# Filler rows written from two queues and a second set of result buffers in a grouped-expert kernel

## The diff under test

Of ACT's four filler groups the first stays, in the turn of pair 1, with its four fillers. The other twelve are issued by SP, two behind the loads of each of the pairs 4 to 9, with a register load for four places in every second of these turns. The results get sixteen tiles in place of eight: groups with an even number use `ty`, groups with an odd one use eight pieces of three tensors that nothing reads any longer (x1T, w_out and the shared expert's sw13). So ACT waits for the scatter of eight pairs ago, and each of the sixteen tiles has a semaphore; SP's waits for scatters count each of them half as often. The core of the diff:

```diff
@@ -283,6 +283,13 @@
         taT_hi = sb("taT_hi", [P, 2, 2, P], F32R)
         taT_lo = sb("taT_lo", [P, 2, 2, P], F32R)
+        more_ty = ([x1T[:, c, n * D:(n + 1) * D] for c in range(DC) for n in range(2)] + [w_out[:, c, :] for c in range(DC)]
+                   + [sw13[:, c, :] for c in range(DC)])
+
+        def result(q, u):
+
+            return more_ty[u] if q else ty[:, u, :]
+
         row_last = sb("row_last", [P, TT, TOPK, ROW])
         later = row_last[:, :, :, :].rearrange("p t k r -> p (t k r)")
         ob = [later[:, 0:TT * D].rearrange("p (t d) -> p t d", d=D), xtok[:, :, :]]
@@ -329,7 +336,7 @@
             sem(n) for n in ("t_xhi", "t_xlo", "t_sl", "t_a", "t_ahi", "t_alo", "t_yc", "t_goes", "t_tail"))
         ld_w13 = [sem(f"ld_w13_{n}") for n in range(NPART)]
         ld_w2, lo_made = sem("ld_w2"), sem("lo_made")
-        res_out = [sem(f"res_out{u}") for u in range(UNROLL)]
+        res_out = [sem(f"res_out{u}") for u in range(2 * UNROLL)]
         ld_last = [sem(f"ld_last{t}") for t in range(TT)]
         f_add, f_root, f_ob, end_stored = (sem(n) for n in ("f_add", "f_root", "f_ob", "end_stored"))
         end_mv, end_root, end_rstd, end_nmr = (sem(n) for n in ("end_mv", "end_root", "end_rstd", "end_nmr"))
@@ -349,7 +356,7 @@
         CONV_DONE = (3, 4, 7, 8)
         SUMS = ((2, 3), (7, 6))
-        PAD_TURNS = 4
+        PAD_ACT, PAD_STEP = 4, 4
         LAST_B = TURN_B + 1
         END_B = B - 1
         ACC_STORED = (B // 2 - 1, B // 2 - 1)
@@ -580,6 +587,18 @@
                 for u in (2 * j, 2 * j + 1):
                     sp.dma_start(xt[:, u, :], rows_d[bass.ds(first_row[u], P), :]).then_inc(ld_xt[u], 16)
+                if isinstance(g, int) and 0 <= g - 1 and PAD_ACT + 2 * ((g - 1) * PAIRS + j) < E:
+                    pads(PAD_ACT + 2 * ((g - 1) * PAIRS + j))
+
+            def pads(e):
+
+                if e == PAD_ACT:
+                    sp.wait_ge(pad_made, 1)
+                if e % PAD_STEP == 0:
+                    pad_at[:] = load_several(sp, pad_row[0:1, e:e + PAD_STEP], PAD_STEP, f"pad{e}", NROWS - P)
+                for n in (e, e + 1):
+                    to, zeros = rows_d[bass.ds(pad_at[n % PAD_STEP], P), :], io["c_pad"][n * P:(n + 1) * P, :]
+                    sp.dma_start(*(rows.rearrange("(a p) r -> a (p r)", a=16) for rows in (to, zeros))).then_inc(padded, 16)
             def between(g):
                 if g == 2:
@@ -598,8 +617,9 @@
                         for n in range(2):
                             sp.wait_ge(stored[n], 16 * ACC_STORED[n])
                     if b in (0,) + CUTS:
-                        for n in range(UNROLL):
-                            sp.wait_ge(res_out[n], 16 * (most_tiles(min(c for c in CUTS if c > b)) // UNROLL))
+                        turns = most_tiles(min(c for c in CUTS if c > b)) // UNROLL
+                        for n in range(2 * UNROLL):
+                            sp.wait_ge(res_out[n], 16 * ((turns + 1 - n // UNROLL) // 2))
                 if u % 2:
                     load_part(b, token_tile(b, u // 2))
@@ -619,8 +639,8 @@
             def end():
-                for n in range(UNROLL):
-                    sp.wait_ge(res_out[n], 16 * NTURN)
+                for n in range(2 * UNROLL):
+                    sp.wait_ge(res_out[n], 16 * ((NTURN + 1 - n // UNROLL) // 2))
                 for t in range(TT):
                     at = (END_B * L + t * P) * PARTS
                     sp.dma_start(yb_end[t].rearrange("p (k d) -> p k d", k=TOPK),
@@ -764,8 +784,8 @@
                         pool.indirect_dma_start(
                             out=parts_d,
                             out_offset=bass.IndirectOffsetOnAxis(ap=goes[:, q_ * UNROLL + u:q_ * UNROLL + u + 1].bitcast(U32), axis=0),
-                            in_=ty[:, u, :], in_offset=None
-                        ).then_inc(res_out[u], 16)
+                            in_=result(q_, u), in_offset=None
+                        ).then_inc(res_out[q_ * UNROLL + u], 16)
                     if k < TOPK:
                         scatters(B - 1, (B - 1) % 2, groups_of(B - 1)[TT - 1][k:k + 1])
@@ -1283,29 +1303,27 @@
                     after(act, t_goes, pair[4] - 2 * PAIRS + 1)
                     after(act, t_yc, 2 * (pair[4] - 2 * PAIRS + 1))
                     sc.copy(tail[:, at:at + 2, :], xt[:, 2 * v:2 * v + 2, D:]).then_inc(t_tail, 1)
-                    if isinstance(pair[4], int) and 1 <= pair[4] <= PAD_TURNS:
-                        pads(pair[4] - 1)
+                    if isinstance(pair[4], int) and pair[4] == 1:
+                        pads()
                 pair = back(g, j, q, h, AT_Y)
                 if pair:
                     g_, v, q_, _, k = pair
                     act.wait_ge(t_y, k + 1)
                     for u in (2 * v, 2 * v + 1):
-                        after(act, res_out[u], 16 * g_)
+                        after(act, res_out[q_ * UNROLL + u], 16 * (g_ // 2))
                     at = q_ * UNROLL + 2 * v
                     sc.copy(goes[:, at:at + 2], tail[:, at:at + 2, 1]).then_inc(t_goes, 1)
                     for n, u in enumerate((2 * v, 2 * v + 1)):
-                        sc.activation(ty[:, u, :], bank[6 + v % 2][:, n * D:(n + 1) * D], ACT.Identity,
+                        sc.activation(result(q_, u), bank[6 + v % 2][:, n * D:(n + 1) * D], ACT.Identity,
                                       scale=tail[:, q_ * UNROLL + u, 0:1]).then_inc(t_yc, 1)
-            def pads(n):
-
-                if n == 0:
-                    act.wait_ge(pad_made, 1)
-                k = E // PAD_TURNS
-                at = load_several(act, pad_row[0:1, n * k:(n + 1) * k], k, f"pad{n}", NROWS - P)
-                for e in range(n * k, (n + 1) * k):
-                    to, zeros = rows_d[bass.ds(at[e - n * k], P), :], io["c_pad"][e * P:(e + 1) * P, :]
+            def pads():
+
+                act.wait_ge(pad_made, 1)
+                at = load_several(act, pad_row[0:1, 0:PAD_ACT], PAD_ACT, "pad", NROWS - P)
+                for e in range(PAD_ACT):
+                    to, zeros = rows_d[bass.ds(at[e], P), :], io["c_pad"][e * P:(e + 1) * P, :]
                     sc.dma_start(*(rows.rearrange("(a p) r -> a (p r)", a=16) for rows in (to, zeros))).then_inc(padded, 16)
             def copy_sum(b, q, t):
```

## The computation

```python
probs = jax.nn.softmax(xf @ gate_w.T, axis=-1)
top_w, top_idx = jax.lax.top_k(probs, TOP_K)            # 4 of 16
top_w = top_w / jnp.sum(top_w, axis=-1, keepdims=True)
h1 = jnp.einsum('td,ehd->teh', xf, w1)                  # hidden size 128
h3 = jnp.einsum('td,ehd->teh', xf, w3)
act = jax.nn.silu(h1) * h3
eout = jnp.einsum('teh,edh->ted', act, w2)
moe_out = jnp.einsum('ted,te->td', eout, combine)       # combine: top_w at the chosen experts
shared = jax.nn.silu(xf @ sw1.T) * (xf @ sw3.T) @ sw2.T
x = _layernorm(x + moe_out + shared)
```

## Where the time went without the edit

| what | value |
| --- | --- |
| runs | 552.97, 555.87, 556.21 us (median 555.87) |
| profiled execution: time | 556.5 us |
| its span, first to last instruction | 554.6 us |
| mean granted clock of PE | 0.964 |
| busy share of the span: PE, PEld, DVE, ACT, POOL | 91, 80, 81, 68, 63% |
| chain that ended last: PE, DVE, ACT, DMA | 71, 14, 5, 4% |

### Profiler output for the unedited kernel

How to read it: one execution, slowest core, us unless ns; L and a number is a source line. 1 busy time by engine, 2 the same in 40 slices (tenths; PEclk the granted TensorE clock), 3 DMA queues, 4 the chain that set the end, 5 groups by cost and what they waited for, 6 DMA issues and landing times.

```text
span 554.6 us, 11085 instructions
## 1 busy us (share of the span) xinstructions
PE 505.9 (91%) x3184; PEld 445.0 (80%) x3184; DVE 451.0 (81%) x1053; ACT 378.1 (68%) x844; POOL 348.1 (63%) x320
## 2 busy tenths in 40 slices
PE   5898899999999999999867789999999999999684
PEld 2687787878788787878555679999999999999563
DVE  6859699999999999999989875455556998898465
ACT  3827294985868588585628356678888787896654
POOL 0150312687868878775878877777766777776730
PEclk9998899999999999999796989999999999999987
DMA  7989862698959497474897976566667999999974
GB/s 226 231 167 386 158 121 55 152 318 206 223 117 204 157 187 200 123 190 119 266 331 251 271 253 197 183 205 215 198 193 232 392 327 348 348 346 351 349 276 165
DMA packets 79006, 128.07 MB, mean 231 GB/s; under 512 B 10358, under 2 KB 57911, under 8 KB 78650
## 3 DMA queue, kind: packets, MB, share of 16 engines
q0 software_dynamic: 28688, 58.35, 37.4%
q1 hardware_dynamic: 42202, 59.09, 36.5%
q10 hardware_dynamic: 8064, 10.00, 5.5%
HBM read 75.89 MB, written 47.35 MB: 222 GB/s over the span
## 4 chain that ended last, share of the span: by engine, by line
PE 71%; DVE 14%; ACT 5%; DMA 4%; issue 4%; ACTq 1%; POOL 1%; SPq 0%; DVEq 0%; POOLq 0%
PE bank L797 10%; PE bank L819 9%; PE bank L1014 8%; PE bank L1015 8%; PE bank L1016 8%; PE bank L851 5%; PE bank L1063 5%; PE bank L933 4%; PE bank L971 4%; PE bank L961 3%; DMA token_parts<-ty,goes 3%; PE bank L1037 3%; PE bank L983 2%; PE bank L841 1%; PE bank L950 1%
## 5 line engine op out<-in xcount | busy, mean ns | idle before, releaser
L764 POOL DMA_INDIRECT token_parts<-ty,goes x144 | 142.1, 987 | 50.7 <-issue 27.4
L735 POOL DMA_INDIRECT expert_rows<-row,slot x112 | 130.1, 1161 | 56.4 <-issue 31.5
L1014 PE MATMUL bank<-w_hi,xtT_hi 128*128 x288 | 87.3, 303 | 0.8 <-DVE xtT_lo L1783 0.8
L1015 PE MATMUL bank<-w_lo,xtT_hi 128*128 x288 | 81.9, 284 | 0.0
L1016 PE MATMUL bank<-w_hi,xtT_lo 128*128 x288 | 81.0, 281 | 0.0
L1768 DVE TENSOR_TENSOR taT_lo<-bank,taT_hi 128x256 fp32r<-128x256 f32 x72 | 30.3, 421 | 44.0 <-ACT taT_hi L1268 43.7
L1298 ACT ACTIVATE ty<-bank,tail 128x256 f32<-128x256 f32 x144 | 60.7, 476 | 0.0
L797 PE MATMUL bank<-zt,mats 128*128 128x256 f32 x256 | 57.0, 381 | 0.0
L1014 PEld LDWEIGHTS bank<-w_hi,xtT_hi 128*128 128x128 f32 x288 | 54.8, 190 | 1.6 <-issue 1.4
L1783 DVE TENSOR_TENSOR xtT_lo<-bank,xtT_hi 128x512 fp32r<-128x512 f32 x72 | 49.5, 689 | 6.7 <-ACT xtT_hi L1281 6.0
L1015 PEld LDWEIGHTS bank<-w_lo,xtT_hi 128*128 128x128 f32 x288 | 54.9, 191 | 0.0
(11 more groups left out here) (229 smaller groups left out, 1339.0 us busy)
## 6 DMA issues: line engine op xcount, KB each, us to landing
xt<-expert_rows SPq DMA_DIRECT2D x144, 129.0 KB
row<-token_parts SPq DMA_DIRECT2D x18, 640.0 KB, 7.1
xT<-in_xT SPq DMA_DIRECT2D x8, 512.0 KB, 5.0
xtok<-in_b_out SPq DMA_DIRECT2D x8, 512.0 KB, 9.5
xtok<-in_x POOLq DMA_DIRECT2D x8, 512.0 KB, 8.0
x<-taps POOLq DMA_DIRECT2D x8, 512.0 KB, 5.2
x<-ups POOLq DMA_DIRECT2D x8, 512.0 KB, 5.3
w_hi<-in_w POOLq DMA_DIRECT2D x1, 4096.0 KB, 16.9
```

What stands on the lines that cost most here:

```text
L735: pool.indirect_dma_start(out=rows_d, out_offset=bass.IndirectOffsetOnAxis(ap=slot[q][:, n:n + 1], axis=0), in_=src[:, n // TOPK, n % TOPK ...
L764: pool.indirect_dma_start(out=parts_d, out_offset=bass.IndirectOffsetOnAxis(ap=goes[:, q_ * UNROLL + u:q_ * UNROLL + u + 1].bitcast(U32), ...
L1014: te_.matmul(ps, x_hi, w_hi, start=first, stop=False)
L1015: te_.matmul(ps, x_hi, w_lo, start=False, stop=False)
```

## Forecast, written ahead of the run

PE, busy 91% of the span, was taken as the bound, so time comes only where it stands or runs slowly. Lead 2.0 + pause 0.4 + sums 2.6 = 5.0 us, giving a median of 550.9, range 547.0 to 556.5.

## On the chip

The edit saved 0.58% of the run time.

The changed kernel took 553.04 us (median of 12 runs) against 556.13 for the kernel before (12 runs): ratio 0.9942, 95% interval 0.9917 to 0.9967. A second measurement, made beside the last experiments, gave 552.72 against 556.90, ratio 0.9908 [0.9872, 0.9945]. So the change is faster by 0.6 to 0.9%. The kernel before, timed against itself, gave 1.0005 [0.9970, 1.0041]; that is what the comparison makes of no change. Executions that were disturbed are left out of the ratios; the profiled one of buffers alone was such a one (560.41 us), so that only distances inside its trace are used.

What follows compares the result with a forecast made beforehand.

Steps and rivals of the forecast that it cites:

- rival 2: End of the turns: POOL doesn't follow PE's lead to the end, only 0.4 + 2.6 = 3.0 us remain, 552.9; chance 0.18.
- First y product near 319.8, slow turn gone, 4.6 us ahead at pair 7: Start of the turns: without three filler groups on ACT, y starts 3.2 us earlier and a slow turn's 1.4 us goes.
- Fillers on SP cost nothing: SP's queue, pairs 5 to 10: loads asked four turns ahead have almost 5 us of cover, so no cost is taken.
- Rival 4: Pairs 5 to 10: fillers hold up loads on SP's queue, 5.8 us slower, 561.7; chance 0.08.
- Pair 16 stands 2.8 us, and the lead falls to 2.0: Pair 16: loads wait for POOL's row scatters, PE stands 2.8 us, then 1.4 goes to a slower clock; 2.0 us lead left.
- Pair 41's point harmless: First parts' load, after scatters of pairs 0 to 31: can go 1.9 us earlier; DVE waits 1.4 us, PE loses nothing.
- POOL's end, 2.0 + 0.4: POOL's last scatter: earlier by the 2.0 us lead it follows and 0.4 us of a pause that goes with the buffers.
- Rival 1: End of the turns: POOL's pause of 2.19 us at 502.52 goes too, gain 6.9 us, 549.0; chance 0.20.
- Sums out of the way, 2.6: End: sums of batches 5 and 6 move up with PE, so DVE's 2.6 us delay on the last parts goes.
- the rest, last sums, roots and store, is unchanged: End of the kernel: the stretch behind DVE's start on the last parts was taken to keep its length.
- ACT's waits for scatters gone, PE's last y some 6 us earlier: End of the turns: sixteen buffers remove ACT's waits for result scatters, so PE's last product ends some 6 us earlier.
- Rival 3: End: only ACT's waits move; last pairs wait for POOL, sums for full transfers; 555.9; chance 0.09.

Runs made afterwards that it cites:

- buffers alone: Kernel before with sixteen result tiles, all four filler groups still on ACT: 555.18 us, 0.9993 of the kernel before.
- store moved: Changed kernel with sums two turns later, 16 unread PE products before the last sums, batch 6's store behind ACT's copy of the last batch's first sum: 552.35 us, 0.9895.
- part 4: Changed kernel with POOL's last four row scatters ahead of the results of pairs 0 to 3: 550.68 us, 0.9875 of the kernel before.

## Looking back

### Why the prediction was right, and where its steps were wrong

The time was forecast at 550.9 in a range of 547.0 to 556.5; it was 553.04. The forecast gain of 5.0 us came out as 3.4 in the first pair of profiles; the ratios make it 3.2 and 5.1 us. The direction was right and the time lies well within the range. That the sum is near is partly luck: POOL's term was too small and the term of the last sums too large, and the two errors offset each other. 552.9 was the time given for rival 2, whose mechanism didn't happen either.

- **First y product near 319.8, slow turn gone, 4.6 us ahead at pair 7: right.** 319.68; no slow turn; 22.13 against 17.51 is 4.62, and in the second profiles 23.51 against 18.82 is 4.69. DVE's last piece of w2 ended at 319.48, just ahead of it, as forecast. One step on the way was off: pair 4's cast came at 318.57, not near 316.4, since its transposes stood at 317.94 themselves.
- **Fillers on SP cost nothing: right.** PE's waits for token rows in the first profile are three, 3.0 us in all: one of 1.14 us at 307.49, ahead of the first SP filler, and those of pairs 16 and 42. Rival 4 is out.
- **Pair 16 stands 2.8 us, and the lead falls to 2.0: mis-sized.** PE waited 0.96 us in one profile of the change and not at all in the other (pair 15 to 16 in 2.79 us), and the lead at pair 18 stayed 4.5 to 4.7 us in these two. Of the other four profiles with the same code up to there three show no wait; one (store moved) waits 1.63 and 0.58 us and loses 2.8 in all, as forecast. The granted clock was 1.00 behind both pauses, so the forecast fall of the clock didn't come. I had PE want the rows at 350.0 and get them at 352.7. POOL was 0.7 us earlier than in the earlier trace rows, the load with it, and the rows were there at 351.4. The 1.4 us for the clock was taken over from a pause of 2.56 us, and neither 0.96 nor 1.63 and 0.58 had such a price. That POOL sets this place was right; part 4 removes the wait.
- **Pair 41's point harmless: wrong in one execution of two.** The load of parts was to go 1.9 us earlier and went 0.7 us earlier, since the scatter before it took 4.42 us to land. DVE stood 3.88 us, not 1.4, and PE lost 2.0 us of its lead. In the other execution none of this happened.
- **POOL's end, 2.0 + 0.4: mis-sized, too low.** The last scatter came 3.7 us earlier, not 2.4, and 7.5 in the second profiles. POOL took the lead up fully: pair 50's first scatter is 2.9 and 4.7 us earlier than before in the two profiles, where PE's pair 43 is 2.5 and 4.7. That puts rival 2 out. Its pause at pair 60 stayed: 1.31 and 2.15 us in the two profiles of the change, 2.19 and 2.98 in those of before. Rival 1 is out but for 0.9 us.
- **Sums out of the way, 2.6, and "the rest, last sums, roots and store, is unchanged": the step that failed.** DVE's first sum of the last batch did come 7.8 us earlier, even after standing 3.28 us for its load; the end didn't follow it. Of the 2.6 us from POOL's last scatter to the end nothing was gained in the first profiles (22.2 us before, 22.5 after) and 1.2 us in the second (to the last store, 18.3 and 17.1). Before, the chain ended over DVE's sums of batch 6; after, it goes over the landing of the last scatter (2.37 us), the load (5.79) and PE's sums (7.62). That path had been nearly as long all the time: PE had its load at 540.68, before DVE began. In the first profile a PE that had idled 7.81 us then ran the sums at the 1.2 GHz level. The time from DVE's first sum of the last batch to the end grew from 11.4 to 15.8 us. I asked what is late next for POOL and for PE in the turns, and didn't ask it here.
- **ACT's waits for scatters gone, PE's last y some 6 us earlier: right, and more.** 9.5 us earlier, and 13.0 in the second profiles, counted from the cast. By itself it brought no time: the sums of the last batch wait for POOL's last scatter.
- **Rival 3, nothing gained: out** by both ratios.

The prediction drew twice on the Trainium skill, page "DMA: Bandwidth & Descriptors". The section "Issuing engines are not separate DMA queues" of the Trainium skill calls the issue time that another engine would save usually small. Fillers moved alone gave 0.9996, as by that rule. But the reason was another one: the first y product did move (13.04 us behind the cast, against 15.33 and 16.97 before), and ACT's waits took the lead back; with sixteen buffers the same move is worth 0.9888 against 0.9955. The section "Queues, rings and completion order" of the Trainium skill has descriptors consumed in ring order, so that loads behind fillers in one queue would wait for them. On SP they may have, but PE saw nothing of it, and no run here measures it.

### What to carry to other kernels

A lead is worth what the next stage's buffers let it keep: fillers moved without buffers and buffers without moved fillers each measured as no change, and both together 0.6 to 0.9% faster. When a stall at the end is to go, read all paths into the last store, not the one that is late: here PE's stood right behind DVE's, and freeing DVE gave nothing in one profile and 1.2 us in the other. And profile the same kernel twice before taking a stall for its property: the one at pair 42, on which three experiments were built, was missing from the second profile of the same code. The same holds for a gain: the last store stood 3.7 us apart in the two profiles of the change.

### What was not expected of the hardware

**A scatter's landing varies more than its start.** POOL gives most result scatters 0.96 us, but from start to release it took 2.37 us (the last one of the change), 4.42 (pair 31's), and 8.83 (kernel before, second profile, at 517.60, where the DMA share was 1.01).

**POOL's row scatters stretch beside DVE's subtractions of w2.** The timelines of POOL and DVE (kernel after):

```profile
310.53 2.03 POOL L755 DMA_INDIRECT expert_rows<-row,slot  x1 [0.30 <-issue]
312.86 0.96 POOL L755 DMA_INDIRECT expert_rows<-row,slot  x1 [0.30 <-issue]
314.13 1.73 POOL L755 DMA_INDIRECT expert_rows<-row_last,slot  x1 [0.30 <-issue]
```
```profile
310.51 1.20 DVE L1629 TENSOR_TENSOR w_lo<-w_lo,w_hi 128x1024 fp32r<-128x1024 f32 x1
...
313.80 1.22 DVE L1629 TENSOR_TENSOR w_lo<-w_lo,w_hi 128x1024 fp32r<-128x1024 f32 x1
```

Eight scatters of this trace start in the first 0.35 us of such a piece and take 1.7 to 2.0 us; one that starts 1.0 us into a piece takes 1.05, and those that start outside take 0.96. That the piece causes it was not tried.
